# Where 64 gathers of edge values are issued: in a scan, between it and the attention, and in one row behind the attention's last bands

## What was changed

Gathers are spread anew. In the scan there are 30 instead of 43: 6, 6, 6 and 12 in its four groups of 16 steps, where there were 9, 9, 9 and 16. Ten gathers, each waiting for the one before, follow between scan and attention, as before. In the units of the attention there were eight, and three behind the last bands that GpSimd cuts; now there are none in the units, and 24 in one row behind these bands.

```diff
-        EARLY = 2 * C - 11
-        GATHER_STEPS = [4, 5, 7, 8, 10, 11, 13, 14, 15] + \
-            [S * j + n for j in (1, 2) for n in range(14) if n % 3] + list(range(3 * S, J * S))
+        EARLY = 2 * C - 24
+        GATHER_STEPS = [5, 7, 8, 10, 11, 13] + [S * j + n for j in (1, 2) for n in (1, 4, 7, 8, 10, 13)] + \
+            [3 * S + n for n in range(S) if n % 4]
...
-            units_gathers = iter(range(EARLY, 2 * C))
             for u in range(UNITS - 1):
                 window_weights(u)
                 if u >= 1:
                     window_bands(u - 1)
-                if u < UNITS - 2:
-                    for i in islice(units_gathers, 2 if u % 3 == 1 else 1):
-                        gather(i)
             window_bands(UNITS - 2)
-            for i in units_gathers:
+            for i in range(EARLY, 2 * C):
                 gather(i)
             pool.wait_ge(gathered, 16 * 2 * C)
```

## What the kernel has to compute

```python
# layer 1: a state-space scan over 256 positions, 16 states
dA = exp(dt_t[..., None] * A)
h = dA * h + (dt_t * u_t)[..., None] * B_t[:, None, :]
...
# layer 2: attention of each position to the 32 up to it, 8 heads
dot = einsum('bthe,btkhe->bthk', q, kw); attn = softmax(dot); out = einsum('bthk,btkhe->bthe', attn, vw)
...
# layer 3: blocks of 32 nodes; an edge inside a block gives its value to the cell (row, column)
edge_feats = edge_feats.at[b_safe, rl, cl].set(ef_flat)
w_bias = edge_feats[..., 3]
scores = scores + w_bias
combined = softmax(scores) + gate(w_bias)
```

## Where the time went without the edit

| | us |
|---|---|
| median of 3 runs | 602.98 |
| lowest, highest | 601.33, 608.59 |
| span of the profiled execution | 606.4 |
| VectorE busy | 481.7 |
| TensorE busy (matmul) | 419.3 |
| GpSimd busy | 340.5 |
| 64 gathers on GpSimd | 64.8 |

### One profiled run, no edit

The page is one execution under the profiler, slowest core; times in us unless marked ns, Lnnn a source line. Parts: engine busy times, 40 slices in busy tenths (PEclk is TensorE's granted clock), DMA queues, the critical chain, the costliest instruction groups (busy, mean ns, idle before and its releaser), DMA issues.

```text
span 606.4 us, 8743 instructions
## 1 busy us (share of the span) xinstructions
PE 419.3 (69%) x3283; PEld 206.2 (34%) x3283; DVE 481.7 (79%) x605; ACT 196.1 (32%) x221; POOL 340.5 (56%) x303
## 2 busy tenths in 40 slices
PE   6787854656677667666776898999283997454851
PEld 2452323222232223222222344577252436331320
DVE  1999998899999999999999336989936569984242
ACT  2665793323323322323322062410021045112210
POOL 6767103659999998999999431699960000520000
PEclk8977987769999999999999989955575995567567
DMA  8640023935554556445451000000000000000000
GB/s 286 182 141 9 3 79 80 211 94 142 148 155 146 149 147 165 140 139 175 143 152 51 0 13 2 1 2 2 2 24 0 1 0 2 1 2 9 3 5 35
DMA packets 29523, 46.11 MB, mean 76 GB/s; under 512 B 18146, under 2 KB 19588, under 8 KB 28452
## 3 DMA queue, kind: packets, MB, share of 16 engines
q1 hardware_dynamic: 27044, 45.12, 26.2%
q0 software_dynamic: 2368, 0.37, 0.5%
q10 hardware_dynamic: 64, 0.00, 0.0%
HBM read 43.57 MB, written 1.11 MB: 74 GB/s over the span
## 4 chain that ended last, share of the span: by engine, by line
DVE 33%; POOL 29%; PE 19%; issue 13%; ACT 3%; DMA 2%; DVEq 1%; ACTq 0%; POOLq 0%; SPq 0%
POOL dBu L888 14%; POOL hit L872 6%; PE ps L2035 4%; POOL work L965 3%; DVE hC L1546 3%; PE ps L2363 2%; DVE hC L1316 2%; POOL work L970 2%; DVE hst L1525 2%; POOL work L954 2%; DVE hC L1312 2%; PE ps L2542 2%; PE ps L2532 1%; DVE work L1798 1%; PE ps L2243 1%
## 5 line engine op out<-in xcount | busy, mean ns | idle before, releaser
L2173 PE MATMUL ps<-hC,ident 128*128 128x512 f32 x256 | 122.4, 600 | 0.0
L1163 ACT ACTIVATE ps<-work,a_neg 128x1020 f32<-128x1020 f32 x64 | 71.2, 1115 | 153.9 <-DVE hst L1525 102.7
L1525 DVE TENSOR_TENSOR_SCAN hst<-ps,dBu 128x1024 f32<-128x1024 f32 x43 | 98.3, 2286 | 5.1 <-POOL dBu L888 3.8
L2157 PE MATMUL ps<-late,pick_state 96*128 96x512 bf16 x128 | 40.4, 398 | 70.4 <-DVE hC L1546 68.3
L872 POOL DMA_INDIRECT hit<-in_L_attn_edge_values,tab_i x64 | 64.8, 1012 | 29.5 <-DMA hit<-in_L_attn_edge_values,tab_i 20.1
L888 POOL TENSOR_TENSOR dBu<-work,dA 128x1024 f32<-128x1024 f32 x32 | 75.4, 2360 | 6.7 <-DMA dA<-b_rows_all 4.0
L2173 PEld LDWEIGHTS ps<-hC,ident 128*128 128x128 f32 x256 | 49.6, 194 | 43.3 <-issue 34.9
L888 POOL TENSOR_TENSOR dBu<-work,b_sb 128x1024 f32<-128x1024 f32 x16 | 39.6, 2475 | 38.7 <-DVE dA L1454 37.2
L1546 DVE TENSOR_TENSOR hC<-hst,ps 128x1024 f32<-128x1024 f32 x43 | 51.5, 1197 | 1.8 <-PE ps L2157 1.0
L1525 DVE TENSOR_TENSOR_SCAN work<-ps,dBu 128x1024 f32<-128x1024 f32 x21 | 48.0, 2286 | 2.6 <-POOL dBu L888 1.8
L2157 PEld LDWEIGHTS ps<-late,pick_state 96*128 96x128 bf16 x128 | 7.9, 98 | 121.8 <-DVE hC L1546 116.4
(11 more groups left out here) (374 smaller groups left out, 821.9 us busy)
## 6 DMA issues: line engine op xcount, KB each, us to landing
dA<-b_rows_all SPq DMA_DIRECT2D x64, 256.0 KB
b_sb<-b_rows_all SPq DMA_DIRECT2D x32, 256.0 KB
work<-b_rows_all SPq DMA_DIRECT2D x32, 256.0 KB
work<-in_L_attn_edge_index SPq DMA_DIRECT2D x6, 1024.0 KB, 6.5
dA<-in_L_attn_edge_index SPq DMA_DIRECT2D x1, 1024.0 KB, 5.0
dBu<-in_L_attn_edge_index SPq DMA_DIRECT2D x1, 1024.0 KB, 8.3
hit<-in_L_attn_edge_values,tab_i POOLq DMA_INDIRECT x64
late<-work SPq DMA_DIRECT2D x12, 64.0 KB, 2.0
```

Of the source, the lines that this page charges most:

```text
L1163: nc.scalar.activation(dst[:, :, 1:], src[:, :, 1:], ACT.Exp, scale=a_neg[:, n:n + 1]).then_inc(dA_sb, 1)
L1525: V.tensor_tensor_scan(h_buf[i % 3], dA_ps[k], dBu[:, k, :], 0.0, ALU.mult, ALU.add).then_inc(scan_done, 1)
L2157: last = T.matmul(bank(2 + h), pick_state[:, n, :, :].rearrange("p v i -> p (v i)"), parts[:, j * NT + h * HALF:j * NT + (h + 1) * HALF], ...
L2173: last = T.matmul(bank(6 + h), ident[:, :], hC[:, i % 2, h * HALF:(h + 1) * HALF], start=False, stop=(n == S - 1))
```

## A guess before measuring

VectorE and waits for GpSimd were taken to pace the scan, VectorE and TensorE the attention units. 5 us from the scan and 2 from the units made 7 us less: 596.0 us predicted, range 592 to 602.

## Timing with the edit

Change in run time: -1.2%.

| | before | after |
|---|---|---|
| median of 4 runs each, us | 602.15 | 596.28 |
| lowest, highest | 600.88, 608.59 | 595.27, 600.87 |
| span of the profiled execution | 606.4 | 593.7 |
| GpSimd busy | 340.5 | 340.4 |
| VectorE busy | 481.7 | 477.6 |

The ratio of the runs is 0.9876, with a 95% interval from 0.9834 to 0.9919: 4.9 to 10.0 us less. It was timed twice more, beside other runs of the kernel before: 594.59 against 604.48 (0.9832, interval 0.9800 to 0.9863) and 593.92 against 604.38 (0.9822, 0.9790 to 0.9854). Medians are of all runs, while ratios and intervals leave out the few runs, of any of these kernels, that came out slower as a whole, so a ratio can say more or less than its two medians.

A forecast was written before the change was run, and what follows sets the result against it.

The forecast's parts named there:

- 5 for the scan: Scan: about 6 us are VectorE's waits for GpSimd; thirteen gathers fewer were to bring 5 of them back.
- The units' term: Attention units: eight gathers leave, but only the two units with two gathers gain, 1 us each, 2 us in all.
- The late row: Behind the last bands: 21 added gathers take about 26 us, end near 461 us and mostly hide before VectorE's read.
- The strongest way to the other side: Late gathers run slowly or their landings queue up; the bias arrives at 495 and the end moves to about 612 us.
- The slow pace of 1.94 us: Row behind the last bands: VectorE slows some gathers to 1.94 us, seen once, so the added 21 take up to 40.
- The chain of stores and loads: Behind the last gather: the indices' stores and loads end 12.5 us later, at 473 to 487 us.

## Afterwards

### Why the prediction was right, and where its terms were off

**The time.** 596.0 us was forecast and 596.28 measured, in the range from 592 to 602. The sum was 7 us, 5 for the scan and 2 for the attention's units; the three timings of the change gave 5.9, 9.9 and 10.5. All lie in the range, but that the first came within 0.3 us of the forecast is luck.

**The largest cause that the traces show is the scan.** The prediction said that of 210.6 us in the scan VectorE needs 204.5 by itself (its terms add up to 204.7), that the 6 us between are waits for GpSimd's product, and that 5 of them come back. The stretch fell to 205.1 us, 5.4 less, in each of three traces of the change, and with the scan's gathers thinned alone it was as short (600.33 us against 604.48, 2.2 to 6.2 us less by the interval). What the prediction had as a matter of number is as much one of place. Three steps with two gathers and two small products hold GpSimd 11.0 us, and 9.7 with one gather, where VectorE needs 9.9. With all 43 gathers kept in the scan, but in two of its groups moved away from these steps, the scan took 209.8 us instead of 212.4. Those two groups of 16 steps took 54.3 us each, against 56.7 and 55.6 before and VectorE's own 54.1.

**The units' term was under-sized.** It was put at 2 us, 1 for each of the two units with two gathers, since VectorE and TensorE pace the others. That units with one gather are nearly free holds: the change with five single gathers put back took 596.41 us, with one before GpSimd's last scaling 595.68, both against 604.37. But the two-gather units are not where the traces gain most: from the first to the seventh unit's sums the change has 45.6 to 46.6 us, the kernel before 45.9 and 46.9. The gain is in the attention's tail, from the seventh unit's sums to its result, which the prediction put at nothing: 16.9 and 17.5 us before, 14.9 to 15.1 after. GpSimd's last three band products run in a row in both kernels. When gathers make its last scaling late, VectorE's product of the last unit comes 0.3 to 0.4 us nearer to the first of the three's start and is held behind all of them, 6.4 to 6.5 us instead of 1.8. Two gathers put back right before GpSimd's last scaling brought it back: product 6.5 us, tail 17.5, and 600.25 us where the change beside it had 593.92. One gather there did not. With the units' gathers taken out alone the kernel took 599.46 us against 604.48, by the ratio of the runs 4.3 to 9.2 us less: more than the forecast 2, and more than the 2 to 3 that the stretches show. So by the times, as far as they resolve it, the units' part is worth no less than the scan's, though the prediction had it at less than half.

**The late row hides, as said.** It was forecast to end at 461 us with 26 us more, the bias being due in VectorE at 482.5. The last gather ended at 460.4, and VectorE read at 479.8 without a wait. The strongest way to the other side, a bias that comes too late, is real and near: with ten more gathers in that row VectorE waited 7.8 us for the loads, and the whole gain was gone, 604.49 us against 604.48. The slow pace of 1.94 us that it rested on was seen for two gathers only (1.66 and 1.79), beside VectorE's last products; nearly all others kept 1.25 us from one to the next. The chain of stores and loads took 12.0 us from the last gather's end with the ten more, where 12.5 was forecast.

**The place of the 24 behind the bands does not matter, as long as GpSimd has nothing due.** With none behind the bands and 34 between scan and attention, one behind the other, the kernel took 594.94 us against 604.37.

**What stays open.** The stretches that follow from the edit add up to about 8 us, and two of three timings gave 10. Two gathers before the last scaling cost 6.3 us where the tail shows 2.4. Ten more behind the bands cost 9.9 where wait and scan show 7.3; there TensorE stood idle for 9.25 us, its granted clock was 0.50 instead of 1.00 behind the wait, and the rest of the kernel took 117.8 us instead of 113.9 to 115.5, in one trace. The stretches led by TensorE differ by 1 to 3 us between traces of one kernel, with its granted clock (from the reading of the bias to the end 113.9 to 116.8 us over five traces of before and the change). Whether the shorter waits of the change also make these stretches shorter on average, by the clock, was not tried, and it is the rival that could account for the missing 2 us.

### What to carry to other kernels

Work slipped into a paced loop is free only step by step: add up what the helper engine does between two hand-overs, not over the loop, and put extra work where no other small work falls. A row of work behind the last consumer is free until its result is due, and worth placing by that slack: here, as an estimate, three to five gathers more would have cost nothing, while ten more cost all of the gain, and the wait that they made left TensorE idle and its clock lower behind it. Where two engines' products meet over SBUF, an engine that is late can hold the other over several instructions, so a delay of 1 us on the helper can come back as 2 or more.

### What the runs showed of the hardware

- VectorE's product of two SBUF operands (128x1024, 1.2 us in itself) took 6.4 to 6.5 us when it came 0.94 to 1.05 us before the start of the second of three GpSimd products in a row, in four traces of three kernels; 0.63 us before it took 1.76 and that GpSimd product 3.05 instead of 2.1. What decides between the two was not found.
- Gathers of 128 values issued without a wait cost GpSimd 1.25 us each, the same for 3 and for 34 in a row; the wait for the last one lasted 2.0 us from its end. One that began while a product of two SBUF operands (896 or 1024 columns) was running on VectorE took 1.66 to 1.95 us instead of 0.95; one that began 0.15 us before such a product took 0.94.
- In the one trace with a long wait for the bias TensorE's granted clock was 1.00 up to its last matmul, and 0.50 from the read on; the wait left it idle for 9.25 us.
